# One of four attention outer products per tile moved from VectorE to GpSimd, in four pieces

## The diff under test

The first of the two products for `kv` is made by GpSimd, in four instructions of 128x512 elements that each have their own place in its order, into a buffer `prod_g` of its own. VectorE makes the other product first, reduces it, and then reduces GpSimd's. `v` and `elu` of the next tile wait for GpSimd's pieces as well. The tables of modelled times, and so the orders of all engines, are new.

```diff
--- before.py
+++ after.py
@@ TIMES: every engine's entries are new; shown are VectorE's and GpSimd's @@
...
     "dve": {
-        "A": {"elu": 3.156, "kvp": (3.734, 4.704), "kvr": (3.777, 4.832), "kv": 5.145, "wp": (5.553, 6.826),
-              "wr": (6.182, 6.961), "rmsa": 7.85, "at1": 9.277, "at": 9.773, "rmsc": 13.179, "x2": 16.872,
-              "bn2": 17.227, "mv2": 17.292, "x3": 21.076, "bn3": 21.313, "mv3": 22.511},
-        "M": {"nb": 1.75, "clip": 1.809, "scan": (2.013, 2.023), "stat": (2.834, 2.835, 2.836, 2.837), "mean": 2.857},
-        "S": {"ln1": (-54.032, -38.369), "x4": ((32.509, 32.519), (36.444, 36.519)), "f_ln": (32.811, 44.773),
-              "out": ((44.57, 45.567, 46.575, 47.574), (57.261, 58.574, 59.574, 60.8))},
+        "A": {"elu": 3.313, "kvp": 3.592, "kvr": (3.792, 4.581), "kv": 5.149, "wp": (5.521, 6.273),
+              "wr": (5.901, 7.509), "rmsa": 8.398, "at1": 9.087, "at": 9.536, "rmsc": 13.049, "x2": 16.868,
+              "bn2": 17.296, "mv2": 17.318, "x3": 20.983, "bn3": 21.056, "mv3": 21.443},
+        "M": {"nb": 1.783, "clip": 1.867, "scan": (1.88, 1.89), "stat": (2.86, 2.861, 2.862, 2.863), "mean": 2.898},
+        "S": {"ln1": (-54.145, -38.201), "x4": ((32.18, 32.184), (36.194, 36.269)), "f_ln": (32.412, 44.466),
+              "out": ((44.319, 45.399, 46.696, 47.696), (57.725, 58.631, 59.691, 60.691))},
     },
     "pool": {
-        "A": {"rmsa": 8.029, "rmsb": 10.239, "rmsc": 13.783, "mv2": 16.885, "mv3": 22.304},
-        "M": {"mean": 2.657},
-        "S": {"ln1": (-52.833, -36.524), "keep": (0.611, 4.057, 8.58, 12.611, 16.605, 20.278, 24.278, 28.022),
-              "f_ln": (32.171, 44.075), "xb": (37.524, 46.003)},
+        "A": {"kvg": (2.989, 3.05, 3.243, 3.906), "rmsa": 8.683, "rmsb": 12.343, "rmsc": 13.907, "mv2": 18.502,
+              "mv3": 21.074},
+        "M": {"mean": 2.872},
+        "S": {"ln1": (-54.51, -37.739), "keep": (0.373, 4.373, 8.355, 12.534, 16.68, 20.514, 24.368, 28.387),
+              "f_ln": (32.684, 44.752), "xb": (33.905, 46.023)},
     },
...
+        prod_g = sb("prod_g", D * H // 2)
...
-            ("kvp", 2 * NJ, nc.vector), ("kvr", 2 * NJ, nc.vector), ("kv", NJ, nc.vector), ("wp", 2 * NJ, nc.vector),
+            ("kvp", NJ, nc.vector), ("kvg", 4 * NJ, nc.gpsimd), ("kvr", 2 * NJ, nc.vector), ("kv", NJ, nc.vector), ("wp", 2 * NJ, nc.vector),
...
+            v_dh, k_eh = (v.rearrange("p (a h) -> p a h", a=HD) for v in (ve[:, :], qk[:, D:]))
+            first_d = prod_g[:, :].rearrange("p (a b c) -> p a b c", a=HD // 2, b=HD)
+
+            def a_kvg(s, arg):
+                j, i = arg
+                d = slice(2 * i, 2 * i + 2)
+                if i == 0:
+                    pool.wait_ge(A["elu"].sem, A["elu"].at(s, j))
+                    pool.wait_ge(A["v"].sem, A["v"].at(s, j))
+                    pool.wait_ge(A["kvr"].sem, A["kvr"].at(s, 2 * j - 1))
+                nc.gpsimd.tensor_tensor(first_d[:, d], v_dh[:, d].unsqueeze(2).broadcast_to([P, 2, HD, H]),
+                                        k_eh.unsqueeze(1).broadcast_to([P, 2, HD, H]), ALU.mult)\
+                    .then_inc(A["kvg"].sem, 1)
...
             def a_v(s, j):
 
                 act.wait_ge(A["pv"].sem, A["pv"].at(s, j))
-                act.wait_ge(A["kvp"].sem, A["kvp"].at(s, 2 * j - 1))
+                act.wait_ge(A["kvp"].sem, A["kvp"].at(s, j - 1))
+                act.wait_ge(A["kvg"].sem, A["kvg"].at(s, 4 * j - 1))
                 nc.scalar.activation(ve[:, :], product["v"], ACT.Copy).then_inc(A["v"].sem, 1)
...
                 dve.wait_ge(A["exp"].sem, A["exp"].at(s, j))
 
                 dve.wait_ge(A["wp"].sem, A["wp"].at(s, 2 * j - 1))
+                dve.wait_ge(A["kvg"].sem, A["kvg"].at(s, 4 * j - 1))
                 nc.vector.scalar_tensor_tensor(qk[:, :], em[:, :], 1.0, a0[:, :], ALU.subtract, ALU.max)\
                     .then_inc(A["elu"].sem, 1)
 
@@ -701,25 +719,24 @@
             q_he, kv_de = qk[:, 0:D].rearrange("p (h e) -> p h e", h=H), kv[:, :].rearrange("p (d e) -> p d e", d=HD)
             part = D // 2
 
-            def a_kvp(s, j, n):
-                i, half_d = 2 * j + n, slice(n * HD // 2, (n + 1) * HD // 2)
-
-                if n == 0:
-                    dve.wait_ge(A["elu"].sem, A["elu"].at(s, j))
-                    dve.wait_ge(A["v"].sem, A["v"].at(s, j))
-                    dve.wait_ge(A["w"].sem, A["w"].at(s, i - 1))
-                else:
-                    dve.wait_ge(A["kvr"].sem, A["kvr"].at(s, i - 1))
-                nc.vector.tensor_tensor(half, v_dh[:, half_d].unsqueeze(2).broadcast_to([P, HD // 2, HD, H]),
+            def a_kvp(s, j):
+
+                dve.wait_ge(A["elu"].sem, A["elu"].at(s, j))
+                dve.wait_ge(A["v"].sem, A["v"].at(s, j))
+                dve.wait_ge(A["w"].sem, A["w"].at(s, 2 * j - 1))
+                nc.vector.tensor_tensor(half, v_dh[:, HD // 2:].unsqueeze(2).broadcast_to([P, HD // 2, HD, H]),
                                         k_eh.unsqueeze(1).broadcast_to([P, HD // 2, HD, H]), ALU.mult)\
                     .then_inc(A["kvp"].sem, 1)
 
             def a_kvr(s, j, n):
 
-                i = 2 * j + n
-                dve.wait_ge(A["kvp"].sem, A["kvp"].at(s, i))
-                nc.vector.tensor_reduce(kv[:, n * part:(n + 1) * part],
-                                        prod[:, :].rearrange("p (n h) -> p n h", h=H), AX_X, ALU.add)\
+                if n == 0:
+                    dve.wait_ge(A["kvp"].sem, A["kvp"].at(s, j))
+                    source, to = prod, kv[:, part:]
+                else:
+                    dve.wait_ge(A["kvg"].sem, A["kvg"].at(s, 4 * j + 3))
+                    source, to = prod_g, kv[:, 0:part]
+                nc.vector.tensor_reduce(to, source[:, :].rearrange("p (n h) -> p n h", h=H), AX_X, ALU.add)\
                     .then_inc(A["kvr"].sem, 1)
 
...
```

More of the change, by code:

```diff
@@ L94 @@
     "pe": {
[L95 to L102, removed]
+        "A": {"t1": 1.727, "qk": 2.464, "v": 3.104, "t2": 13.396, "w1": 15.526, "w2": 16.582, "t3": 20.194,
+              "ffn": 21.031, "t4": 23.164},
@@ new lines @@
+        "M": {"z": (0.072, 1.118), "h": (0.374, 1.268), "turn": (2.675, 2.796), "back": (4.297, 4.362)},
+        "S": {"fuse": ((31.994, 32.02, 32.053, 32.063), (36.03, 36.043, 36.053, 36.063)),
+              "f_t": ((34.845, 34.886), (47.678, 47.711)),
+              "f_g": ((35.491, 36.491, 37.283, 38.492, 39.49, 40.371, 41.581, 42.527), (48.527, 49.527, 50.472,
+             51.472, 52.472, 53.162, 54.162, 55.162)),
+              "f_o": ((44.174, 44.533, 45.325, 46.586), (56.615, 57.615, 59.439, 60.456))},
@@ L103 @@
     },
     "act": {
[3 rows of a table removed]
[L108 to L112, removed]
[3 rows of a table added]
+              "back": (3.881, 4.188)},
+        "S": {"f_n": ((33.43, 33.44, 33.45, 33.48), (45.828, 45.838, 45.848, 45.858)),
+              "f_t": ((34.873, 34.9), (47.665, 47.814)),
+              "f_g": ((35.695, 36.695, 37.804, 38.695, 39.751, 41.01, 42.01, 43.01), (49.01, 50.01, 51.01, 52.01,
+             53.01, 54.01, 54.973, 56.01))},
@@ L446, in f_xb @@
                                         ALU.add).then_inc(Fv["xb"].sem, 1)
-            run_all(pool, "pool", {"ln1": a_ln1, "rmsa": a_rmsa, "rmsb": a_rmsb, "rmsc": a_rmsc, "mv2": a_x2,
+            run_all(pool, "pool", {"ln1": a_ln1, "kvg": a_kvg, "rmsa": a_rmsa, "rmsb": a_rmsb, "rmsc": a_rmsc, "mv2": a_x2,
                                    "mv3": a_x3, "keep": m_keep, "mean": m_mean, "f_ln": f_ln, "xb": f_xb})
@@ L872, in f_out @@
                     .then_inc(Fv["out"].sem, 1)
-            run_all(dve, "dve", {"ln1": a_ln1, "elu": a_elu, "kvp": lambda s, p: a_kvp(s, *p),
+            run_all(dve, "dve", {"ln1": a_ln1, "elu": a_elu, "kvp": a_kvp,
                                  "kvr": lambda s, p: a_kvr(s, *p), "kv": a_kv, "wp": lambda s, p: a_wp(s, *p),
```

## The computation

```python
xn = _rms(x, g1)
Q = jnp.einsum('bsf,ef->bse', xn, Wq).reshape(b, s_len, H, HD)      # H = HD = 16
K = jnp.einsum('bsf,ef->bse', xn, Wk).reshape(b, s_len, H, HD)
V = jnp.einsum('bsf,ef->bse', xn, Wv).reshape(b, s_len, H, HD)
pQ = jax.nn.elu(Q)
pK = jax.nn.elu(K)
Q1, Q2 = jnp.split(pQ, 2, axis=-1)
K1, K2 = jnp.split(pK, 2, axis=-1)
kv1 = jnp.einsum('bshe,bshd->bsed', K1, V) * SCALE
kv2 = jnp.einsum('bshe,bshd->bsed', K2, V) * SCALE
w1 = jnp.einsum('bshe,bsed->bshd', Q1, kv1)
w2 = jnp.einsum('bshe,bsed->bshd', Q2, kv2)
attn = w1 - lmb * w2
...
a = jnp.clip(1.0 - z, CLAMP_LO, CLAMP_HI)                           # recurrence, per layer and direction
h = _linear_scan(a, z * h_tilde)
```

## Baseline

| | |
|---|---|
| time, median of 3 runs | 4922.37 us (4921.75 to 4934.07) |
| the profiled execution's own time | 4925.57 us, its span 4923.4 us |
| TensorE (PE) busy | 4458.2 us, 91% of the span |
| VectorE (DVE) busy | 4463.7 us, 91% |
| ScalarE (ACT) busy | 3047.6 us, 62% |
| GpSimd (POOL) busy | 2535.3 us, 51% |
| mean granted TensorE clock | 0.968 |
| chain that ended last | PE 40%, DVE 30%, issue 17%, POOL 6%, ACT 5% |
| VectorE, two products for kv, line 713 | 584.1 us, 256 times |
| VectorE, their reduces, line 721 | 583.3 us, 256 times |
| TensorE's longest wait from 2000 to 3000 us | 35.6 us: line 1015 for ScalarE's mn, line 588 |

### Its profile

How to read it: one execution, slowest core, us unless ns; L and a number is a source line. 1 busy time by engine, 2 the same in 40 slices (tenths; PEclk the granted TensorE clock), 3 DMA queues, 4 the chain that set the end, 5 groups by cost and what they waited for, 6 DMA issues and landing times.

```text
span 4923.4 us, 67859 instructions
## 1 busy us (share of the span) xinstructions
PE 4458.2 (91%) x18178; PEld 2813.6 (57%) x18178; DVE 4463.7 (91%) x6937; ACT 3047.6 (62%) x5691; POOL 2535.3 (51%) x3108
## 2 busy tenths in 40 slices
PE   2578899999999999999998999999999999999998
PEld 1334556565566656656565665656566565656665
DVE  7999999999999999999999999999999999997442
ACT  1356666666666666666666766666666666666553
POOL 2656555555555555555555555565565555554111
PEclk7579999999999999999999999999999999999999
DMA  2000000000000000000000000000000000000000
GB/s 81 5 5 5 5 9 10 5 10 6 9 10 9 10 5 9 6 10 10 5 14 6 5 10 9 10 5 9 6 9 10 9 10 5 10 5 5 5 5 13
DMA packets 35632, 47.22 MB, mean 10 GB/s; under 512 B 1440, under 2 KB 34336, under 8 KB 34848
## 3 DMA queue, kind: packets, MB, share of 16 engines
q1 hardware_dynamic: 34368, 39.09, 2.4%
q10 hardware_dynamic: 864, 3.35, 0.2%
HBM read 25.66 MB, written 16.78 MB: 9 GB/s over the span
## 4 chain that ended last, share of the span: by engine, by line
PE 40%; DVE 30%; issue 17%; POOL 6%; ACT 5%; DVEq 1%; ACTq 0%; DMA 0%; POOLq 0%; SPq 0%
PE ph L985 8%; PE pf L919 7%; PE pz L985 6%; DVE gh L829 5%; PE a L919 5%; DVE prod L713 4%; DVE m_st L836 4%; PE pf L1041 4%; PE tu L1004 4%; DVE kv L721 4%; DVE wv L746 4%; PE tu L919 4%; PE tu L1015 3%; POOL m_rs L376 3%; POOL m_rs L384 2%
## 5 line engine op out<-in xcount | busy, mean ns | idle before, releaser
L564 ACT ACTIVATE ga<-pz,bz_half 128x512 f32<-128x512 f32 x512 | 358.0, 699 | 682.1 <-PE pz L985 675.4
L985 PE MATMUL ph<-hs,wgru 128*128 128x512 f32 x1536 | 751.4, 613 | 0.0
L588 ACT ACTIVATE mn<-tu,m_rs 128x256 f32<-128x256 f32 x1024 | 524.2, 569 | 366.4 <-POOL m_rs L384 365.4
L985 PE MATMUL pz<-hs,wgru 128*128 128x512 f32 x1536 | 724.1, 594 | 0.0
L829 DVE TENSOR_TENSOR_SCAN gh<-ga,gh 128x512 f32<-128x512 f32 x512 | 606.3, 1225 | 18.2 <-issue 13.9
L374 POOL TENSOR_TENSOR r<-ms,consts 128x16 f32<-128x16 f32 x128 | 139.7, 1091 | 891.5 <-DVE ms L753 891.5
L713 DVE TENSOR_TENSOR prod<-ve,qk 128x2048 f32<-128x2048 f32 x256 | 584.1, 2282 | 3.5
L721 DVE TENSOR_REDUCE kv<-prod 128x128 f32<-128x2048 f32 x256 | 583.3, 2278 | 3.4
L738 DVE TENSOR_TENSOR prod<-qk,kv 128x2048 f32<-128x2048 f32 x256 | 585.1, 2285 | 0.2
L746 DVE TENSOR_REDUCE wv<-prod 128x128 f32<-128x2048 f32 x256 | 578.2, 2259 | 0.4
L376 POOL TENSOR_TENSOR r<-r,neg_half 128x16 f32<-128x16 f32 (+1 forms) x256 | 553.3, 2161 | 20.0
(11 more groups left out here) (116 smaller groups left out, 8938.7 us busy)
## 6 DMA issues: line engine op xcount, KB each, us to landing
xa<-in_x SPq DMA_DIRECT2D x32, 512.0 KB, 3.9
out_x<-xf SPq DMA_DIRECT2D x32, 512.0 KB, 2.9
wgru<-in_wgru SPq DMA_DIRECT2D x1, 4096.0 KB, 23.5
ff<-in_ff ACTq DMA_DIRECT2D x2, 1024.0 KB, 11.1
w12f<-in_w12f ACTq DMA_DIRECT2D x1, 768.0 KB, 6.2
wqkv<-in_wqkv SPq DMA_DIRECT2D x1, 768.0 KB, 14.2
wfuse<-in_wfuse SPq DMA_DIRECT2D x1, 512.0 KB, 22.7
rows<-in_rows ACTq DMA_DIRECT2D x1, 392.0 KB, 2.9
```

What stands on the lines that cost most here:

```text
L985: last = nc.tensor.matmul(zh[z][:, :], wgru[:, w, z, i, c * P:(c + 1) * P], src[:, i], start=i == 0, stop=i == C - 1)
```

## On the chip

Faster: a run takes 2.8% less time than it did.

| | before | changed |
|---|---|---|
| median of 4 runs | 4922.06 us (4909.79 to 4934.07) | 4784.14 us (4780.19 to 4792.25) |
| ratio | | 0.9722, 95% interval 0.9695 to 0.9749 |
| PE busy | 4458.2 us, 91% | 4451.6 us, 93% |
| VectorE busy | 4463.7 us, 91% | 4322.7 us, 90% |
| GpSimd busy | 2535.3 us, 51% | 3419.5 us, 71% |

The changed kernel is 138 us faster. Timed again later, it took 4790.45 us against 4919.50 us, ratio 0.9737 (0.9717 to 0.9758).

A forecast was written before the change was run, and what follows sets the result against it. VectorE was taken to keep TensorE at about 94%, TensorE's own work being a floor close below. Gains of 30 us filling and 95 us steady gave 4922 - 125 = 4797 us, between 4690 and 4935 us.

The forecast's parts named there:

- The floor: Steady stretch: TensorE's own work bounds the time close below; TensorE could go from 94% to 98% busy, at most 165 us.
- the filling: Stretch from 200 to 307 us, VectorE alone setting the pace: some 14 tiles at 2.26 us, about 30 us gained.
- The steady term: Steady stretch of some 4,100 us: a little over half of at most 165 us gained, 95 us.
- GpSimd's price: GpSimd's four pieces: 1.5 us each, 5.8 us per tile, 750 us in all; GpSimd about 3300 us, under 70%.
- VectorE at 89%: Steady stretch: VectorE at 89% busy after the move, one reason to count on only a little over half the gain.
- Roots later: GpSimd's normalisation roots, awaited by ScalarE then TensorE, stand behind the pieces and come later by up to a piece.
- The other side: Pieces and VectorE's products exclude each other, roots late: 128 tiles lose net 0.6 us each, 5000 us; slower: chance 0.15.

## Review

### Why the prediction was right, and what it missed

**The main cause.** VectorE was what held TensorE back, and taking one product of 2.28 us per tile off it let TensorE go from 94% to 97% busy (3392 to 3499 of 3600 us between 600 and 4200 us). The change took 138 us off, 4922 to 4784 (ratio 0.9722, 0.9695 to 0.9749). With the new orders but the product back on VectorE the kernel took 4910 us: 120 us or more above the change, and a ratio of 1.0076 to the kernel before on the same chip, where that took 4876 us. With the old orders and GpSimd's pieces shrunk to 32 elements (most of the product is left out, so VectorE was relieved and GpSimd was hardly in its way) it took 4741 us, a ratio of 0.9639. The relief is thus worth 3.6% under the old orders when GpSimd's share costs almost nothing, and the new orders by themselves give little: 4910 us lies between the kernel before's 4876 on that chip and its 4922 in the first measurement.

**What the new orders are for.** The prediction took them as given and put no term on them; this step was missing. With the old orders and full pieces the kernel took 4856 us, only 0.4% under the kernel before on the same chip, and 66 to 72 us more than the change (4784 and 4790 us, timed elsewhere). GpSimd's pieces and VectorE's two-input instructions shut each other out, and under the old orders this hit VectorE's scan (710 us in all, against 602 with the short pieces of 32 elements), for which TensorE then waited 88 us. Under the new orders the scan kept its 602 us, the waits fell on the product ahead of it (420 us, against 314 with short pieces), and TensorE waited 26 us for the scan. With short pieces the old orders were no slower, 4741 us against 4754, each timed on another chip. That it is the place of the pieces against the scan, and no other entry of the new table, is read from these rows; it was not tried alone. Short pieces also stand for less time ahead of GpSimd's roots; TensorE's waits for the scaled tiles `mn` fell only from 70 to 58 us with them under the old orders, and VectorE's 33 us of idle time for GpSimd's product went to nothing, while its busy time fell by 222 us; so the exclusion is the larger part.

**The floor.** The prediction said that TensorE's own work is a floor close below, and counted on a little over half of the way from 94% to 98% busy. It reached 97%. Cutting the pieces to 32 elements under the new orders took 121 us off VectorE's busy time (4323 to 4202) and 30 to 36 us off the kernel (4754 us), with TensorE at 97% in both; 25 us fewer of TensorE's own busy time (4451.6 to 4426.9, at a mean granted clock of 0.967 and 0.971) lie in that. TensorE is now the pace in the steady stretch; the chain of waits went from PE 40%, DVE 30%, issue 17% to PE 72%, DVE 11%, issue 7%.

**The sum, term by term.** The forecast gain was 125 us: 30 in the filling, for some 14 tiles at 2.26 us, and 95 in the steady stretch. The measured gain was 138 us. In the traces it is 16 us up to the first scan (314.7 to 298.9 us), 127 us from the first scan to the last (4521.5 to 4394.8), and 3 us lost in the drain. The filling was over-sized by its price per tile and hardly by its count: the products of 13 tiles lie ahead of the first scan in both kernels, 29.7 us of work, but VectorE's busy time there fell by 25.1 us only (283.2 to 258.1) and its idle time grew by 9.3 us, 4.1 of them waits for GpSimd's roots and 2.5 for its product. The steady term was under-sized, since TensorE came closer to its floor than half way. That the sum came out 13 us from the measured gain is partly luck: the two errors have opposite signs, and the orders on which the gain hangs had no term.

**GpSimd's price.** Forecast: pieces of 1.5 us and about 750 us in all. An undisturbed piece took 1.24 us (four are 5.0 us), the mean one 2.0 us, 1008 us in all; GpSimd's share is 71% and not under 70%. The estimate fell between the two: it was taken from means that already held some waiting (0.81 us for 128x256 and 2.77 us for 128x1024, where the median ones of the whole run took 0.73 and 2.44), but less of it than the pieces met. The Trainium skill, GPSIMD Engine Reference, "Performance versus the Vector engine", has 4497 ns on GpSimd for a `tensor_tensor` add with N=2048 fp32. The trace agrees: with the product as one multiplication of 128x2048 it took 4506 ns in the median.

**VectorE at 89%.** The prediction reckoned with VectorE at 89% busy in the steady stretch. This missed: it is at 96% (3452 of 3600 us). Part is that the same passes now take less time, part that its two-input instructions count as busy while they wait for GpSimd: 289 us of work left it and its busy time fell by 141 (4463.7 to 4322.7).

**Roots later.** The prediction feared that the pieces would delay the roots that TensorE waits for through ScalarE. TensorE's waits for `mn` between 600 and 4200 us fell instead, from 136 us (120.2 + 16.1) to 61 us (36.9 + 24.2). Part of that is the new orders: with them and the product on VectorE these waits came to 89 us.

**The other side.** As the strongest way to a slower kernel the prediction named the exclusion: VectorE waits up to 1.5 us for each of four pieces, 5000 us in all. Under the new orders the waits in VectorE came to 0.9 us per tile (the 121 us that went with short pieces, in 128 tiles), mostly off TensorE's path. The mechanism is real, though: with GpSimd's product as one instruction, at the place of the first piece, the kernel took 5070 us, a ratio of 1.0402, as VectorE's product took 5.80 us in the median instead of 2.29. Whichever engine began first kept the other out until its instruction ended: in the timeline GpSimd's began 0.93 us earlier, took its 4.50 us, and VectorE's ended 2.15 us after it. The Trainium skill, SBUF — State Buffer, "Who interferes with whom", says that a VectorE instruction with two inputs in SBUF contends with a GpSimd one that reads SBUF, and its section "SBUF: two separate sides" that the first to start keeps the shared ports for its whole instruction. The trace agrees. The reduces, with one input, stayed free: their means were 2.26 to 2.29 us in every run.

### What to carry to other kernels

Work moved from a full VectorE to GpSimd can pay even at twice the price (4.5 against 2.3 us for the whole product here), as long as its pieces are short: the same product in four pieces made this kernel 2.8% faster, in one piece 4% slower. The one piece was tried in one place only. Check where in VectorE's order the pieces run: here the same pieces gave 4856 us (0.4% under the kernel before on the same chip) when they met the scan that TensorE waits for, and 4784 to 4790 us (2.6 to 2.8% under) with the orders in which they met the product ahead of it. Once the relieved engine is no longer the pace, its busy share says little; ask the chain of waits and the next engine's share.

### What the runs showed of the hardware that was not expected

The exclusion is by whole instructions and goes both ways: with four pieces the two engines took turns (a piece grew from 1.24 to at most 3.37 us, VectorE's `gh` product from 1.22 to at most 2.30 us), and with one long instruction VectorE lost 3.5 us at a time. The scan of VectorE, with two inputs, is shut out too: its mean went from 1225 to 1428 ns where the pieces met it, and to 1216 ns with pieces of 32 elements. And not every instruction with one input stays free as the reduces do: the `tensor_scalar` of 128x1024 on `ga` went from 690 to 734 ns in the mean with the change and to 741 ns with the old orders and full pieces; with no pieces on GpSimd and the new orders it took 684 ns.

TensorE's own busy time for the same 18178 matmuls differed with the mean granted clock: 4420.8 us at 0.975 (old orders, short pieces), 4451.6 us at 0.967 (the change), 4531.0 us at 0.952 (one instruction on GpSimd). What moved the clock was not followed.

The same kernel before took 4876 us on one chip and 4922 and 4920 us in the other two measurements, 1%. On the first of these chips the change was not timed, so whether it would have gained 138 us or some 90 us there is open.
